# Two program-order edits in a four-layer graph kernel: block sums ahead of root products on TensorE, and an expanded weight built one stage earlier on VectorE

## The chip, the cores and the metric

The kernel runs on one core of a Trainium2 chip. The core has five engines with their own instruction streams: TensorE (PE, with its weight loads shown as PEld), VectorE (DVE), ScalarE (ACT), GpSimd (POOL) and SyncE (SP). They meet only through semaphores. Each engine runs its own stream in the order in which it is written, so an instruction that waits holds up everything behind it. The metric is the device time of one execution in microseconds (us). The kernel before takes 4126.06 us, the median of three runs (4126.05 to 4126.34).

## The reference: what is computed

The input is a table x of 100,000 nodes with 16 features, and 50,000 edges sorted by target. Four layers follow each other. Each normalises the rows of x, cuts them at zero (h), lets every edge fetch the row of h at one of its ends, turns it into a 16-number message, adds the messages up per node, and adds the result to x:

```python
h = jnp.maximum(_layernorm(x, axis=-1), 0.0)
x = x + _L2_gnn_ref(h, edge_index, edge_attr_8, ...)     # the third layer, "layer 2"

def _edgeconv(x, edge_index, edge_attr, ln_g, ln_b, We, be, Wr, bias):
    h = relu(_layernorm(x, ln_g, ln_b))
    w = (edge_attr @ We + be).reshape(-1, IN_C, HALF)
    msg = einsum('ei,eio->eo', h[src], w)
    return segment_sum(msg, dst) + h @ Wr + bias          # called once for each direction
```

Layers are counted from 0. Layer 2 is the one that has, beside the edge messages, a product of every node's own row with a 16x8 matrix (`h @ Wr`) for each of the two directions; the kernel calls it the root term. Layer 3 uses two more weight matrices, of which the kernel builds an expanded product, W4, for the node update at its very end.

## The kernel before, in words

The whole of x and of h stays in on-chip memory, 784 nodes for each of 128 partitions, in 7 chunks. Each layer has a node stage (`nodes(l)`: load the sums of the layer before, add them to x, normalise, write the rows to the node table in device memory) and an edge stage (`edges(l)`). The node stage of layer 2 is `nodes_twice`.

In an edge stage the edges lie sorted in 448 slots of 128, and eight slots make a group, so a stage has 56 groups, in 14 rounds of a ring of four. For one group g of layer 2:

- POOL gathers the source rows with eight indirect DMAs (L478) into one of four ring buffers.
- PE transposes the node rows of the root term (L615) and the gathered rows (L636). ACT applies gain, shift and relu on the way out of PSUM (L847, L855).
- PE multiplies with the expanded edge weights: two products into psX (L608) and two "late products" into psK (L584).
- PE forms the root products of up to two blocks of nodes (L625, `root_products`) in psR.
- PE forms the eight block sums of the group before, g-1: a 128x128 selection matrix times a 128x224 spread matrix for each of eight slots (L563). They are written as `upper_sums` (slots 4 to 7, then free banks of psK) and `lower_sums` (slots 0 to 3, into the banks that the late products of g have just left, so they wait for VectorE to have used those).
- DVE multiplies the four products with the edge attributes (L1257), waits for the root products of g, reduces (L1265, two instructions), spreads the messages over the 14 nodes of a block (L1197), runs a scan over the eight block sums of g-1 (L1219, `run`), and adds the root term and the bias to x (L1301, L1303, `root`). Its next instructions are the selection for g+1 (L1192) and the products of g+1.
- SP stores the scanned sums and fetches the edge records.

Three waits matter. `root_products(g)` waits for the first half of `root(g-1)` on DVE (semaphore r_added) and for ACT (r_rowsS). `upper_sums(g)` waits for `run` in group g-1 to be over (e2_run), besides older results. The reductions of g on DVE wait for the root products of g (root_s["sums"]).

In layer 0 and in layer 3, PE also runs dummy matmuls (`spin`) between the sums; in layer 2 it does not. W4 is built by eight DVE instructions from a small PE product in psR that is made at the end of layer 1's edge stage. It lies in the memory of W1, the weight of layer 1, and is first read at the end of layer 3. PE waits for it (w4_ready) before the first transpose of layer 2.

Of the kernel before, what the change touches and what calls it, by code (L numbers as in the profile page):

```python
# [72 lines left out]
def build_gnn(nc, x_in, src_in, dst_in, attr2_in, attr8_in, attr8_rev_in, ew_in, w0_in, slw_in, w1_in,  # L73
# [10 lines left out]
    with ctx:  # L84
# [176 lines left out]
        def v3(ap, f=D):  # L261
            return ap.rearrange("p (u f) -> p u f", f=f)
# [253 lines left out]
        def _(pe):  # L516
# [23 lines left out]
            def spin(n):  # L540

                for _ in range(n):
                    nc.tensor.matmul(psT[:, 256:512], ident[:, :], keep[0][:, 0:256], start=True, stop=True)  # L543

            for l in range(4):
# [13 lines left out]
                def sums_of(q, tiles):  # L559
                    par = q % 2  # L560
                    for t in tiles:
                        o = t // 2 * 512 + t % 2 * BW
                        nc.tensor.matmul(psK[:, o:o + BW], at_lo[par][:, t * P:(t + 1) * P],  # L563
                                         spread[par][:, t * BW:(t + 1) * BW], start=True, stop=True)\
                            .then_inc(e["summed"], 1)

                def sums(i, k, half, first=False):

                    q = i * RING + (k - 1)
                    if half == 0:  # L570
                        pe.wait_ge(e["spread"], q + 1)
                        pe.wait_ge(e["lo"], q + 1)
                    if not first:
                        pe.wait_ge(e["run"], q * G + (4 * half + 4 - G))
                    sums_of(q, range(4 * half, 4 * half + 4))

                def late_product(g, m):

                    s, row, high, w = parts[m]
                    if g == 1:  # L580
                        pe.wait_ge(e["used"], m + 1)
                    elif g > 1:
                        pe.wait_ge(e["run"], (g - 2) * G + 2 * (m - 1))
                    nc.tensor.matmul(psK[:, (m - 2) * 512:(m - 2) * 512 + w.shape[1]],  # L584
                                     featT[row:row + high, s * P:(s + 1) * P], w[row:row + high, :],
                                     start=True, stop=True).then_inc(e["prod"], 1)

                def upper_sums(g):

                    pe.wait_ge(e["spread"], g)  # L590
                    pe.wait_ge(e["lo"], g)
                    if g > 1:
                        pe.wait_ge(e["run"], (g - 1) * G)
                    sums_of(g - 1, range(4, 8))

                def lower_sums(g):

                    for b in range(2):
                        pe.wait_ge(e["used"], g * n + 3 + b)
                        sums_of(g - 1, (2 * b, 2 * b + 1))  # L600

                def product(i, k, m, first):
                    g = i * RING + k
                    s, row, high, w = parts[m]
                    if not first:
                        pe.wait_ge(e["used"], (g - 1) * n + (m + 1))

                    nc.tensor.matmul(psP[m % 2][:, 0:w.shape[1]], featT[row:row + high, s * P:(s + 1) * P],  # L608
                                     w[row:row + high, :],
                                     start=True, stop=True).then_inc(e["prod"], 1)  # L610

                def root_rows(i, k):
                    pe.wait_ge(root_s["rows"], i * RING + (k + 1))
                    for b in range(BLOCKS[k][1]):
                        nc.tensor.transpose(psT[:, 256 + b * P:256 + (b + 1) * P], rootH[:, b * P:(b + 1) * P],  # L615
                                            ident[:, :])

                def root_products(i, k, first):
                    g = i * RING + k
                    pe.wait_ge(root_s["rowsS"], g + 1)  # L620
                    if not first:
                        pe.wait_ge(root_s["added"], g)
                    for b in range(BLOCKS[k][1]):
                        for s in range(2):
                            kk = nc.tensor.matmul(psR[:, b * P:(b + 1) * P],  # L625
                                                  rootT[:, (2 * s + b) * P:(2 * s + b + 1) * P],
                                                  Wroot[s], start=s == 0, stop=s == 1)
                    kk.then_inc(root_s["sums"], 1)

                def group(i, k, first=False, second=False):  # L630
                    g = i * RING + k
                    if l:
                        pe.wait_ge(gath[k], i * GATHERED + (PAST_GATHERED[l] + GATHERED))
                        if l == 2:
                            root_rows(i, k)
                        nc.tensor.transpose(psT[:, (k % 2) * P:(k % 2 + 1) * P], rows[k][:, :], ident[:, :])\  # L636
                            .then_inc(e["bandT"], 1)
                        pe.wait_ge(e["bandS"], g + 1)
                        for m in range(2):
                            product(i, k, m, first)  # L640
                    if n == 4:
                        for m in range(2, 4):
                            late_product(g, m)
                        if l == 2:
                            root_products(i, k, first)
                        if not first:
                            upper_sums(g)
                        if not first:
                            lower_sums(g)
                        if l == 1:  # L650
                            spin(4)
                    elif not first:
                        sums(i, k, 0, second)
                        spin(4)
                        sums(i, k, 1, second)
                        spin(6)

                for k in range(RING):
                    group(0, k, k == 0, k == 1)
                for i in range(1, ROUNDS):  # L660
                    for k in range(RING):
                        group(i, k)
# [313 lines left out]
        def _(dve):  # L976
# [354 lines left out]
            for l in range(4):  # L1331
                nodes(l)
                if l == 0:
                    own.did(V.memset(acc[1], 0.0))
                    own.settle()
                    own.close()
                if l == 2:
                    dve.wait_ge(w4_psum, 1)
                    for v in range(8):
                        k = V.tensor_scalar(W4[:, v * 256:(v + 1) * 256].rearrange("p (k i) -> p i k", k=D),  # L1340
                                            v3(psR[:, 0:256]), rowmask[:, v:v + 1], NORM_LIN, ALU.mult, ALU.mult)
                    k.then_inc(w4_ready, 1)
                edges(l)

            def halved(c, q):
                dve.wait_ge(up["half"], c * QUADS + (q + 1))
# [62 lines left out]
```

## Time and profile before

| | |
|---|---|
| median of three runs | 4126.06 us |
| profiled execution | 4126.05 us, span 4124.3 us |
| mean granted TensorE clock | 0.736 |
| PE busy | 2355.1 us, 57% |
| DVE busy | 2868.0 us, 70% |
| ACT busy | 1201.1 us, 29% |
| POOL busy | 2738.8 us, 66% |
| layer 2 edge stage, first gather to last scan | 2412.5 to 3007.7 us |

The busy shares are means over stages with different limits; none of them says what a change in the edge stage of layer 2 is worth. In the chain that ended last, POOL has 49% and "issue" (time between POOL's gathers in which nothing is waited for) 20%, DVE 19%, PE 8%. Matmul records may be missing here and there, so a row can count fewer matmuls than were run.

### The profile page before, as it was taken

Reading aid. Unit: us, or ns where it says so; the run is one execution under the profiler, and the core shown is the slowest. Engines: PE = TensorE matmul, PEld = TensorE weight load, DVE = VectorE, ACT = ScalarE, POOL = GpSimd, SP = SyncE. Lnnn points to the kernel's source line nnn. Section 1 sums busy time; section 2 is a strip of 40 time slices with the busy share of each in tenths; the row PEclk is TensorE's granted clock in tenths of the full one; section 3 lists DMA queues with packets and bytes.
Section 4 is the critical chain, followed back from the end, with each engine's and each line's share of the span. In section 5 each row is a group of like instructions: output and inputs, shape, how many; then the busy total and the mean of one; then the engine's idle time right before and its main releaser. Section 6 shows DMA issues by size and latency. Waiting matters only on the chain.

```text
span 4124.3 us, 32712 instructions
## 1 busy us (share of the span) xinstructions
PE 2355.1 (57%) x9418; PEld 1700.1 (41%) x9418; DVE 2868.0 (70%) x4332; ACT 1201.1 (29%) x3002; POOL 2738.8 (66%) x2799
## 2 busy tenths in 40 slices
PE   2200038788700000888888037777616998969998
PEld 1100027777600000566666025555505777753333
DVE  8894026666572000999999879999876888858887
ACT  1000013333440000444443235555413433421111
POOL 3777777777777777776664047777606777747776
PEclk7555569999855555888888568888758999985656
DMA  6001013333641000233335323333642333351010
GB/s 185 9 18 62 8 41 104 106 113 105 93 131 32 5 5 7 84 99 93 92 100 87 102 71 106 113 105 106 91 136 81 111 102 102 111 87 33 20 36 27
DMA packets 200536, 321.45 MB, mean 78 GB/s; under 512 B 83898, under 2 KB 166698, under 8 KB 199971
## 3 DMA queue, kind: packets, MB, share of 16 engines
q1 hardware_dynamic: 112848, 265.61, 18.2%
q0 software_dynamic: 82368, 21.64, 9.1%
q10 hardware_dynamic: 5140, 32.09, 2.0%
q8 instruction: 76, 1.25, 0.1%
q14 instruction: 104, 0.85, 0.1%
HBM read 66.90 MB, written 252.21 MB: 77 GB/s over the span
## 4 chain that ended last, share of the span: by engine, by line
POOL 49%; issue 20%; DVE 19%; PE 8%; DMA 2%; SPq 1%; ACT 0%; POOLq 0%; DVEq 0%
POOL rows L478 31%; POOL edges_by_dst L462 9%; POOL edges_by_src L462 9%; PE psX L720 6%; DVE work L1219 5%; DVE natD L1244 3%; DVE psX L1249 3%; DVE natS L1354 2%; DMA rows<-table,rec 1%; DVE h L1105 1%; PE psK L563 1%; PE psK L700 1%; DVE psX L1102 1%; PE psK L691 1%; DVE work L1347 1%
## 5 line engine op out<-in xcount | busy, mean ns | idle before, releaser
L478 POOL DMA_INDIRECT rows<-table,rec x1792 | 1693.5, 945 | 906.2 <-issue 534.1
L563 PE MATMUL psK<-work 128*128 128x224 f32 x3584 | 902.3, 409 | 447.6 <-DVE work L1197 292.4
L563 PEld LDWEIGHTS psK<-work 128*128 128x128 f32 x3584 | 782.3, 225 | 598.9 <-issue 549.9
L1219 DVE SCALAR_TENSOR_TENSOR work<-work,keep,psK 128x224 f32<-128x224 f32 x1792 | 801.2, 447 | 113.2 <-PE psK L563 55.3
L830 ACT ACTIVATE work<-iota,rec 128x128 f32<-128x128 f32 x1792 | 546.1, 391 | 575.4 <-PE psK L563 358.0
L543 PE MATMUL psX<-keep,ident 128*128 128x256 f32 x2648 | 638.1, 389 | 0.0
L543 PEld LDWEIGHTS psX<-keep,ident 128*128 128x128 f32 x2648 | 522.8, 198 | 62.8 <-issue 1.5
L462 POOL DMA_INDIRECT edges_by_dst<-natD,pos x391 | 374.6, 958 | 184.1 <-issue 127.1
L462 POOL DMA_INDIRECT edges_by_src<-natS,pos x391 | 374.3, 957 | 127.3 <-issue 127.3
L1197 DVE TENSOR_TENSOR work<-at_hi,psX 128x1792 f32<-128x1792 f32 x224 | 452.4, 2019 | 6.2 <-ACT psX L872 0.4
L636 PE MATMUL psX<-ident,rows 128*128 128x128 f32 x168 | 51.1, 304 | 658.3 <-DMA rows<-table,rec 658.2
L509 POOL TENSOR_TENSOR work<-natS 128x512 f32<-128x512 f32 x196 | 243.3, 1257 | 152.9 <-DVE natS L1354 152.9
L850 ACT ACTIVATE natD<-psX 128x128 f32<-128x128 f32 x112 | 31.0, 277 | 1047.7 <-PE psX L636 1047.7
L720 PE MATMUL psX<-natD,work 32*128 32x512 f32 x784 | 304.0, 1037 | 18.6 <-DVE natS L1354 18.0
L1228 DVE TENSOR_TENSOR psX<-rows,rec 128x128 f32<-128x128 f32 x56 | 16.9, 302 | 424.9 <-DMA rows<-table,rec 424.8
L636 PEld LDWEIGHTS psX<-ident,rows 128*128 128x128 f32 x168 | 24.5, 146 | 683.4 <-issue 497.3
L1354 DVE TENSOR_TENSOR natS<-psX,h 128x1024 f32<-128x1024 f32 x196 | 238.7, 1218 | 73.0 <-PE psX L720 72.9
L1237 DVE TENSOR_TENSOR natD<-hats 128x128 f32<-128x128 f32 x56 | 15.9, 284 | 382.2 <-ACT hats L821 382.2
L834 ACT ACTIVATE work<-work,one 128x1024 f32<-128x1024 f32 x224 | 257.2, 1148 | 7.3
L608 PE MATMUL psX<-natD 32*128 32x512 f32 (+2 forms) x672 | 183.8, 626 | 91.2 <-ACT natD L847 49.3
L584 PE MATMUL psK<-natD 32*128 32x512 f32 (+1 forms) x448 | 170.5, 613 | 8.7 <-DVE work L1219 8.6
L615 PE MATMUL psX<-ident,natD 128*128 128x128 f32 x98 | 25.0, 328 | 244.5 <-DMA rows<-table,rec 244.3
(149 smaller groups left out, 2534.9 us busy)
## 6 DMA issues: line engine op xcount, KB each, us to landing
scan<-work SPq DMA_DIRECT2D x224, 896.0 KB
rows<-table,rec POOLq DMA_INDIRECT x1792
table<-h ACTq DMA_DIRECT2D x28, 896.0 KB, 3.6
work<-scan SPq DMA_DIRECT2D x168, 112.0 KB, 2.0
rec<-edges_by_dst SPq DMA_DIRECT2D x112, 84.0 KB
natD<-scan SPq DMA_DIRECT2D x56, 112.0 KB, 2.0
edges_by_dst<-natD,pos POOLq DMA_INDIRECT x391
edges_by_src<-natS,pos POOLq DMA_INDIRECT x391
```

Of the source, the lines that this page charges most:

```text
L462: pool.indirect_dma_start(out=rec_by[s].ap(), out_offset=bass.IndirectOffsetOnAxis(ap=pos[s][0:n, u:u + 1], axis=0), in_=nat[0:n, u * F:(u ...
L478: pool.indirect_dma_start(out=rows[k][:, u * D:(u + 1) * D], out_offset=None, in_=table.ap(), in_offset=bass.IndirectOffsetOnAxis(ap=rec[k ...
L509: nc.gpsimd.tensor_tensor(hf, w[:, :, :, 0:8], w[:, :, :, 8:16], ALU.add).then_inc(up["half"], 1)
L543: nc.tensor.matmul(psT[:, 256:512], ident[:, :], keep[0][:, 0:256], start=True, stop=True)
L563: nc.tensor.matmul(psK[:, o:o + BW], at_lo[par][:, t * P:(t + 1) * P], spread[par][:, t * BW:(t + 1) * BW], start=True, stop=True)\
L608: nc.tensor.matmul(psP[m % 2][:, 0:w.shape[1]], featT[row:row + high, s * P:(s + 1) * P], w[row:row + high, :], start=True, stop=True).the ...
L720: k = nc.tensor.matmul(psQ[q % 2][:, j * 512:(j + 1) * 512], rt[two, b * P:(b + 1) * P], W4[two, m * 512:(m + 1) * 512], start=True, stop= ...
L830: a = S.activation(at_lo[par][:, t * P:(t + 1) * P], iota1[:, :], ACT.Abs, bias=field(l, k, LO[ORDER[l]])[:, t, :])
L834: S.activation(at_lo[par], at_lo[par], ACT.Relu, scale=-1.0, bias=one[:, :]).then_inc(e["lo"], 1)
L1197: V.tensor_tensor(spread[par].rearrange("p (u c f) -> p u c f", c=BC, f=D), v3(at_hi[par][:, :], BC)[:, :, :, None].to_broadcast([P, G, BC ...
L1219: V.scalar_tensor_tensor(acc[par][:, t * BW:(t + 1) * BW], was, keep[s][:, bass.ds(q * G + t, 1)], psK[:, o:o + BW], ALU.mult, ALU.add).th ...
L1354: V.tensor_tensor(products(q)[0], psQ[q % 2].rearrange("p (u k i) -> p u k i", k=D, i=D), v3(h[:, bass.ds(c * CW + 64 * q, 64)])[:, :, Non ...
```

## The change

Both edits reorder instructions; none is added or removed. On PE, in the edge stage of layer 2, the upper half of the block sums is issued ahead of the root products instead of behind them. On DVE, the eight instructions that build W4 are issued after the edge stage of layer 1, ahead of the node stage of layer 2, instead of behind that node stage.

```diff
@@ -641,10 +641,10 @@
                     if n == 4:
                         for m in range(2, 4):
                             late_product(g, m)
+                        if not first:
+                            upper_sums(g)
                         if l == 2:
                             root_products(i, k, first)
-                        if not first:
-                            upper_sums(g)
                         if not first:
                             lower_sums(g)
@@ -1334,13 +1334,13 @@
-                if l == 2:
+                edges(l)
+                if l == 1:
                     dve.wait_ge(w4_psum, 1)
                     for v in range(8):
                         k = V.tensor_scalar(W4[:, v * 256:(v + 1) * 256].rearrange("p (k i) -> p i k", k=D),
                                             v3(psR[:, 0:256]), rowmask[:, v:v + 1], NORM_LIN, ALU.mult, ALU.mult)
                     k.then_inc(w4_ready, 1)
-                edges(l)
```

PE's stream in one group of layer 2 (a group with one block of root rows), with the semaphores that each instruction waits for. Before:

```order
L584 MATMUL psK<-natD 128x288 [waits e2_run] x2
L625 MATMUL psX<-natD 128x128 [waits r_added,r_rowsS]
L625 MATMUL psX<-natD 128x128
L563 MATMUL psK<-work 128x224 [waits e2_run,e2_lo,e2_spread]
L563 MATMUL psK<-work 128x224 x3
L563 MATMUL psK<-work 128x224 [waits e2_used]
L563 MATMUL psK<-work 128x224
L563 MATMUL psK<-work 128x224 [waits e2_used]
L563 MATMUL psK<-work 128x224
```

The same group of the changed kernel:

```order
L584 MATMUL psK<-natD 128x288 [waits e2_run] x2
L563 MATMUL psK<-work 128x224 [waits e2_run,e2_lo,e2_spread]
L563 MATMUL psK<-work 128x224 x3
L625 MATMUL psX<-natD 128x128 [waits r_added,r_rowsS]
L625 MATMUL psX<-natD 128x128
L563 MATMUL psK<-work 128x224 [waits e2_used]
L563 MATMUL psK<-work 128x224
L563 MATMUL psK<-work 128x224 [waits e2_used]
L563 MATMUL psK<-work 128x224
```

The first four L563 are the upper sums. They have moved to between the late products and the root products; the lower four stand where they stood. In three of four groups there are four L625 instead of two.

DVE's stream where the edge stage of layer 1 (L1197, L1219) gives way to the node stage of layer 2 (L1153, L1102), in the changed kernel:

```order
L1197 TENSOR_TENSOR work<-at_hi,psX 128x1792
L1219 SCALAR_TENSOR_TENSOR work<-work,keep,psK 128x224 x16
L1341 TENSOR_SCALAR natD<-psX,rowmask 128x16x16 x8
L1153 TENSOR_TENSOR x<-x,work 128x1792
L1102 TENSOR_REDUCE psX<-x 128x112
```

The L1341 row is W4. In the kernel before it is L1340, behind the last normalisation (L1182) of the node stage of layer 2 and ahead of the first selection (L1192) of its edge stage.

## Rows read from the trace of the kernel before

**Rows 1.** Stretch, length, busy PE, PEld, DVE, ACT, POOL, then granted clock, DMA, GB/s.
```profile
2430.00:2992.00 562.00, 394.91 (x1842) 317.19 (x1843) 509.56 (x982) 297.44 (x770) 411.29 (x434) 0.84 0.41 103
```

**Rows 2.** POOL's gathers and waits, 2400 to 2985 us: totals, times, longest.
```profile
L478 POOL DMA_INDIRECT rows<-table,rec x448: 940/944/1191, 2412.5 to 2972.3; - x150
POOL rows L478 <- issue: 136.2, 447, 0.3
```

**Rows 3.** Timeline of DVE, one group: start, length, instruction, idle before and releaser.
```profile
2715.97 0.41 DVE L1301 TENSOR_TENSOR x<-x,psX 128x256 f32<-128x256 f32 x1
2717.68 0.81 DVE L1257 TENSOR_TENSOR natD<-psK,rec 128x288 f32<-128x288 f32 x2
2718.99 1.42 DVE L1265 TENSOR_REDUCE psX<-natD 128x64 f32<-128x576 f32 x2 [0.50 <-PE psX L625]
2722.44 3.83 DVE L1219 SCALAR_TENSOR_TENSOR work<-work,keep,psK 128x224 f32<-128x224 f32 x8
2726.18 0.41 DVE L1301 TENSOR_TENSOR x<-x,psX 128x256 f32<-128x256 f32 x1
```

**Rows 4.** Timeline of PE, the same group.
```profile
2713.99 0.44 PE L615 MATMUL psX<-ident,natD 128*128 128x128 f32 x2 [1.80 <-DMA rows<-table,rec]
2716.02 0.86 PE L584 MATMUL psK<-natD 64*128 64x288 f32 x4
2716.81 2.07 PE L625 MATMUL psX<-natD 128*128 128x128 f32 x8
2718.67 3.73 PE L563 MATMUL psK<-work 128*128 128x224 f32 x16
```

**Rows 5.** Waits, 2424 to 3010 us: who waited for whom, total, times, longest.
```profile
PE psX L625 <- DVE x L1301: 30.4, 33, 1.6
DVE psX L1265 <- PE psX L625: 17.8, 24, 1.3
DVE work L1219 <- PE psK L563: 9.7, 13, 2.7
```

**Rows 6.** Root products' weight loads (min/median/max ns), then their group in the costliest list.
```profile
L625 PEld LDWEIGHTS psX<-natD x392: 186/333/339, 2427.7 to 2990.7; 128*128 128x128 f32 x196
L625 PEld LDWEIGHTS psX<-natD 128*128 128x128 f32 x392 | 73.8, 279 | 62.5 <-issue 53.4 <-ACT natD L855 9.0
```

**Rows 7.** Timeline of PE: root products and block sums at either level of the clock.
```profile
2447.42 1.13 PE L625 MATMUL psX<-natD 128*128 128x128 f32 x8 [0.92 <-DVE x L1301]
2448.39 3.19 PE L563 MATMUL psK<-work 128*128 128x224 f32 x16
...
2478.17 2.08 PE L625 MATMUL psX<-natD 128*128 128x128 f32 x8
...
2259.66 6.28 PE L563 MATMUL psK<-work 128*128 128x224 f32 x16 [3.38 <-DVE work L1219]
```

**Rows 8.** Timeline, first and last reduction and last scan of layer 2's edge stage.
```profile
2429.83 1.42 DVE L1265 TENSOR_REDUCE psX<-natD 128x64 f32<-128x576 f32 x2 [1.26 <-PE psX L625]
...
2992.10 1.42 DVE L1265 TENSOR_REDUCE psX<-natD 128x64 f32<-128x576 f32 x2
...
3003.89 3.83 DVE L1219 SCALAR_TENSOR_TENSOR work<-work,keep,psK 128x224 f32<-128x224 f32 x8 [2.68 <-PE psK L563]
```

**Rows 9.** Timeline of PE, a late group near the stage's end.
```profile
2976.21 0.69 PE L615 MATMUL psX<-ident,natD 128*128 128x128 f32 x2 [4.41 <-DMA rows<-table,rec]
2980.23 2.08 PE L625 MATMUL psX<-natD 128*128 128x128 f32 x8
```

**Rows 10.** Timeline around W4's new place, and around its old one.
```profile
2265.98 3.83 DVE L1219 SCALAR_TENSOR_TENSOR work<-work,keep,psK 128x224 f32<-128x224 f32 x8 [4.53 <-PE psK L563]
2284.28 2.03 DVE L1153 TENSOR_TENSOR x<-x,work 128x1792 f32<-128x1792 f32 x1 [14.47 <-DMA work<-scan]
...
2408.59 3.91 DVE L1340 TENSOR_SCALAR natD<-psX,rowmask 128x256 f32<-128x256 f32 x8
2412.51 0.94 POOL L478 DMA_INDIRECT rows<-table,rec  x1 [180.90 <-DMA table<-h]
```

## The prediction, written before the changed kernel ran

> **What bounds the kernel now.** The shares of busy time do not say it, so I went stage by stage. The busy time by stretch comes first: in the middle of layer 2's edge stage DVE is busy 509.6 of 562 us, POOL 411.3, PE 394.9, at a granted clock of 0.84 [rows 1]. DVE looks like the limit, but the waits of POOL say otherwise: it issues 448 gathers from 2412.5 to 2972.3 us, and apart from the start its only idle time is 447 pieces of "issue", 136.2 us in all, that is, it waits for no semaphore [rows 2]. So POOL runs free at (2972.3 - 2412.5) / 447 = 1.252 us for a gather, 10.02 us for a group of eight.
>
> Next the timeline of DVE for one group [rows 3]: from root term to root term it takes 2726.18 - 2715.97 = 10.21 us, of which it waited 0.50 us for the root products. Without that wait DVE needs 9.7 us. So two engines run within 0.3 us of each other: POOL sets 10.0 us and DVE would do 9.7. The PE timeline fits: PE waits 1.80 us for the gathered rows at the head of the group [rows 4]. In the whole stage DVE waited 17.8 us for root products and 9.7 us for block sums, and PE waited 30.4 us for DVE's root term ahead of its root products [rows 5]. The slack that an edit on PE may use up is thus about 0.3 us in a group, 56 times.
>
> From the first reduction of the stage (2429.83) to the last (2992.10) are 562.3 us for 55 groups, 10.22 us each; the last scan ends at 3007.7 [rows 8]. The excess over 10.02 comes at the end, where PE waited up to 4.41 us for gathered rows [rows 9].
>
> **Edit 1, PE's order in layer 2.** No instruction is added. What changes is what stands between the end of DVE's scan and the root products. Before, root products of g wait for the first root instruction of g-1 on DVE, which comes right behind the scan and lasts 0.41 us. They then run, and DVE meanwhile does the rest of the root term, the selection and the four products, 2718.49 - 2716.38 = 2.1 us [rows 3]. The root products take 1.13 us at the full clock and 2.08 us at half [rows 7], so they fit, or nearly: hence the small waits of 0 to 1.3 us. The upper sums ran behind them, under the reduction and the spreading, where nobody waited.
>
> After, PE stands at the upper sums until the scan has ended, runs them, and only then runs the root products, and DVE cannot reduce before those. Queued behind the waiting upper sums are the root products, the lower sums and the transposes of the next group; DVE waits for the first of these. This makes a loop that contains both engines, once a group: scan ends, upper sums, root products, reduction, spreading, scan.
>
> Its terms:
> - Reduction's start to the scan's end: 2722.44 + 3.83 - 2718.99 = 7.28 us [rows 3].
> - Two handoffs by semaphore. PE starts 2716.81 where its releaser ended at 2716.38 and it was otherwise busy until 2716.88, so this pair gives no number. I take 0.17 us for both together; the reduction follows the root products' end (2716.81 + 2.07 = 2718.88) by 0.11 [rows 3, 4], so the bounds are 0.1 to 0.25.
> - Upper sums, half of a group's sums: 3.19 / 2 = 1.6 us at the full clock, 6.28 / 2 = 3.14 us at half [rows 7].
> - Root products, two blocks (three groups in four): 1.13 or 2.08 us [rows 7]. For one block I take half of what scales with the count: estimates of 0.7 and 1.2 us.
> - Off for overlap: the sums start 2718.67, 0.21 us before the end of the instructions ahead of them [rows 4]. At the full clock 0.1, at half 0.2.
>
> At the full clock: 7.28 + 0.17 + 1.6 + 1.13 - 0.1 = 10.08 us, with one block 9.65, mean 9.97 us. That is POOL's own pace: no loss. At half the clock: 7.28 + 0.17 + 3.14 + 2.08 - 0.2 = 12.47, with one block 11.6, mean 12.25 us, 2.2 us above POOL's pace. So the clock decides. For the root products, the weight loads last 186 ns at the full level (2.4 GHz) and 333 ns at the lower one (1.2 GHz); the mean is 279 and the median 333, so (279 - 186) / (333 - 186) = 63% of them ran at the lower level [rows 6]. This is far more than the whole stretch shows (a clock of 0.84 is 32% of the time at half). The reason is their place: PE comes out of a wait for gathered rows, does little in the transposes and the products, and the clock has fallen by the time the root products run; in the group at 2976, behind a wait of 4.41 us, the root products took 2.08 us [rows 9]. In the changed kernel it is the upper sums that come first behind such a thin stretch (the wait for the scan instead of the wait for rows), and the root products follow. I take two parts in three at half the clock for both, close to the 63%. The loop is then 9.97 + 0.67 x (12.25 - 9.97) = 11.50 us, and DVE's wait for the root products is 11.5 - 9.7 = 1.8 us a group where it was 17.8 / 56 = 0.3.
>
> The loop is longer than POOL's 10.0 us, so POOL stops being the bound; it runs ahead until the ring of four holds it. The slow gathers at the end, 562.3 - 55 x 10.02 = 11 us, are then hidden, which is why I set the loop against 10.22 and not 10.02: 55 x 11.50 = 632.5 us in place of 562.3, +70 us. The end of the stage (last reduction to last scan, 15.6 us) keeps its form. What is saved: the 9.7 us that DVE waited for block sums, since the sums now end no later; but of these 2.7 us lie in the final group, which has no upper sums inside it to move, and the other 7 us are cover that the loop sum already leaves out. Nothing is taken off for it. Bounds of edit 1: 0 us (all at the full clock) and 55 x 12.25 - 562.3 = +111 us (all at half).
>
> The Trainium skill, "TensorE: Matmul & The Clock Gate", section "HAM oscillation — how this bites in real kernels", tells that a PE stalled between bursts falls back to the lower clock and starts every burst cold. By that rule each group would run both parts at half: 55 x 12.25, +111 us. The trace agrees in direction and not in full, with 63% where the rule would have 100%.
>
> **Edit 2, W4 on DVE.** Eight instructions, 3.91 us at 2408.59, move to behind the last scan of layer 1, which ends at 2269.8; DVE then sits idle 14.47 us for the loads of the sums [rows 10]. The loads do not depend on W4. So in the new place it costs nothing; if that cover were gone it would cost 3.9 us. In the old place it ran from 2408.59 to 2412.50, while POOL waited for the last store of the node table until 2412.51, and the first reduction of layer 2 came only at 2429.83 [rows 8]. Removing it frees nothing. PE's wait for it comes earlier and PE has nothing to do there. Edit 2: 0, bounds -0.5 to +3.9 us.
>
> **Sum.** The profiled execution took 4126.05 us, the median of the runs is 4126.06, so no correction. 4126 + 70 + 0 = 4196 us.
>
> **Rivals.**
> A. *Every group cold.* As above, 4126 + 111 = 4237 us. For it: upper sums now come straight behind the wait. Against it: in the present order 37% of the root products run at full clock although they too stand behind a thin stretch. Chance 0.10. This is the outcome that the Trainium skill's section named above would have.
> B. *The clock stays up and the loop hides under POOL.* Mean 9.97 against 10.02 us: 4126 us, within 5. It needs both parts at the full level nearly always. For it: the stretch is 68% at full clock. Against it: the 63% above. Chance 0.06, and 0.07 more for a part-way case (a third at half: 10.7 us a group, +28 us, 4154 us).
> C. *PE's gap is filled, and the kernel gets faster.* Ahead of the root products PE now idles 30.4 us for DVE's root term [rows 5]. If the upper sums were ready at that time they would fill this gap, and the waits of DVE (17.8 for root products with a clock that no longer falls, 7 for sums) would shrink by up to 10 us at the stage's end: 4116 us. It decides only if DVE's scan is over well before PE reaches the upper sums, that is, if DVE leads PE. In one group the scan was over by 2715.97 and the late products at 2716.88 [rows 3, 4]: just so here, and in groups where PE waits for L1301 it is the other way. Even then the sums add 1.6 us in front of a product for which DVE already waits. Chance 0.03.
> D. *The W4 move exposes something* (up to 3.9 us) or is a gain: inside the other cases.
>
> **How the numbers follow.** The forecast (half to four fifths at the lower clock, 55 x 11.11 to 55 x 11.79 us, or 4175 to 4212 us) has 0.74, the three rivals and the part-way case the rest. The range reaches from just above the part-way case, 4160, to 4226. This kernel's measurement can tell 0.2% (8 us) from no change. Faster: rival C, 0.03. Same: rival B, 0.06. Slower: 0.91.
>
> **What would show it.** If right: in layer 2's edge stage DVE waits about 100 us for root products (L1265 on L625) in nearly all groups; PE waits for DVE's scan at L563 and no longer for L1301; PE's wait for gathered rows is almost gone; POOL shows waits for records or rows instead of "issue" alone; the stage's reductions stand 11.5 us apart; layers 0, 1 and 3 keep their times; W4 (L1341) at about 2269.8 with DVE's idle time before L1153 shortened by the same 3.9 us. It would be wrong if the groups kept 10 us, if the lower-clock share of L563 and L625 were far from two thirds, or if another stage moved.

## The result, and the profile after

The changed kernel takes 4219.4 us in the median of four runs, against 4126.1 us for the kernel before in the same series: a ratio of 1.0229, with a 95% interval of 1.0211 to 1.0247. It is slower by 93 us; 70 were forecast. The profiled execution took 4218.45 us, its span is 4216.7 us against 4124.3.

The kernel before was run again beside each experiment; single runs of it lay between 4113 and 4129 us, and its medians were 4120.2, 4122.4 and 4123.4 us. So a few microseconds of any one profile are its own, and every ratio below is taken against the runs of the kernel before that stood beside that experiment.

First the stages. The first gather of layer 2 starts at 2412.5 us before and 2409.4 after; the last scan of layer 2 ends at 3007.7 before [rows 8] and at 3096.8 after. So the edge stage of layer 2 is 92.2 us longer. Everything ahead of it is 3.1 us shorter, everything behind it 3.3 us longer.

The page of the changed kernel, busy time, share of the span and instructions of each engine:

```profile
span 4216.7 us, 32712 instructions
PE 2432.8 (58%) x9418; PEld 1746.0 (41%) x9418; DVE 2864.7 (68%) x4332; ACT 1201.1 (28%) x3002; POOL 2737.6 (65%) x2799
```

The instruction counts are those of before. DVE, ACT and POOL have the same busy time within a few microseconds; only PE has 78 us more (2432.8 against 2355.1). The same matmuls ran, but more of them at the lower clock. The middle of the stage (length, busy PE, PEld, DVE, ACT, POOL, granted clock, DMA, GB/s), to be laid beside [rows 1]:

```profile
2430.00:3080.00 650.00, 475.18 (x1838) 366.46 (x1839) 502.24 (x978) 297.31 (x769) 407.65 (x432) 0.78 0.33 88
```

The clock fell from 0.84 to 0.78. The waits of the stage in the changed kernel (who waited for whom, total us, times, longest), beside [rows 5]; then POOL's gathers, beside [rows 2], and the reductions, from first to last start, beside [rows 8]:

```profile
PE psX L615 <- DMA rows<-table,rec: 161.9, 3, 157.2
DVE psX L1265 <- PE psX L625: 130.8, 56, 3.1
POOL rows L478 <- issue: 124.0, 405, 0.5
POOL rows L478 <- DMA rec<-edges_by_dst: 95.6, 42, 4.1
PE psK L563 <- DVE work L1219: 53.9, 43, 4.0
PE psK L563 <- ACT work L834: 15.3, 12, 1.3
L478 POOL DMA_INDIRECT rows<-table,rec x448: 938/944/1185, 2409.4 to 3051.4; - x150
L1265 DVE TENSOR_REDUCE psX<-natD x112: 750/756/761, 2426.7 to 3083.3; 128x64 f32<-128x576 f32 x112
```

DVE's wait for the root products went from 17.8 us in 24 groups to 130.8 us in all 56. PE's wait for DVE's root term (30.4 us before) is gone, and in its place PE waits for the scan. PE waits for gathered rows only three times, one of them the start of the stage: POOL is ahead, and now it is POOL that waits, 95.6 us for edge records that are fetched when DVE has spread a group. From the first reduction to that of the last group are 655.9 us instead of 562.3 (each group has two, 0.66 us apart, so 0.66 us is taken off the last start), 11.93 us a group instead of 10.22.

Two groups in the middle, from the timeline of all engines (start, length, instruction, idle before and releaser):

```profile
2740.38 3.82 DVE L1219 SCALAR_TENSOR_TENSOR work<-work,keep,psK 128x224 f32<-128x224 f32 x8
...
2744.35 3.18 PE L563 MATMUL psK<-work 128*128 128x224 f32 x8 [1.28 <-DVE work L1219]
...
2747.36 0.61 PE L625 MATMUL psX<-natD 128*128 128x128 f32 x4
2747.70 1.44 PEld L563 LDWEIGHTS psK<-work 128*128 128x128 f32 x8
2747.81 1.68 PE L563 MATMUL psK<-work 128*128 128x224 f32 x8
2748.08 1.42 DVE L1265 TENSOR_REDUCE psX<-natD 128x64 f32<-128x576 f32 x2 [1.45 <-PE psX L625]
...
2751.47 3.82 DVE L1219 SCALAR_TENSOR_TENSOR work<-work,keep,psK 128x224 f32<-128x224 f32 x8
...
2754.24 1.15 ACT L834 ACTIVATE work<-work,one 128x1024 f32<-128x1024 f32 x1
...
2755.44 3.33 PE L563 MATMUL psK<-work 128*128 128x224 f32 x8 [1.28 <-ACT work L834]
...
2758.56 1.92 PE L625 MATMUL psX<-natD 128*128 128x128 f32 x8
2760.06 1.86 PEld L563 LDWEIGHTS psK<-work 128*128 128x128 f32 x8
2760.27 2.00 PE L563 MATMUL psK<-work 128*128 128x224 f32 x8
2760.58 1.42 DVE L1265 TENSOR_REDUCE psX<-natD 128x64 f32<-128x576 f32 x2 [3.12 <-PE psX L625]
```

This is the loop of the prediction, link by link: the scan ends at 2744.20, the upper sums start 0.15 us later, the root products follow 3.01 us after that, the reduction 0.11 us after their end. Read the durations as well. The upper sums (L563 x8) take 3.18 and 3.33 us where the lower ones, the same matmuls, take 1.68 and 2.00. The upper sums run at 1.2 GHz and the lower ones behind them mostly at 2.4. The pattern repeats in every round of four groups, at the same places, to the end of the stage: in 53 of the 54 groups behind the second, 3.0 to 3.1 us lie between the start of the upper sums and that of the root products, where the run at 2.4 GHz further down has 1.54.

### The profile page after: what moved, and what is told of

It is laid out like the page before. It is cut to its first block, busy times and chain, and to the rows that moved or that the text cites. A ratio compares the mean times of both kernels' runs of the same rounds, so it can differ in the third digit from the quotient of the medians.

```text
span 4216.7 us, 32712 instructions
## 1 busy us (share of the span) xinstructions
PE 2432.8 (58%) x9418; PEld 1746.0 (41%) x9418; DVE 2864.7 (68%) x4332; ACT 1201.1 (28%) x3002; POOL 2737.6 (65%) x2799
## 3 DMA queue, kind: packets, MB, share of 16 engines
q1 hardware_dynamic: 112848, 265.61, 17.8%
## 4 chain that ended last, share of the span: by engine, by line
POOL 39%; DVE 24%; issue 19%; PE 14%; ACT 2%; DMA 1%; SPq 1%; POOLq 0%; DVEq 0%
POOL rows L478 21%; POOL edges_by_dst L462 9%; POOL edges_by_src L462 9%; DVE work L1219 8%; PE psX L720 6%; PE psK L563 5%; DVE natD L1244 3%; DVE psX L1249 3%; PE psX L625 2%; DVE natS L1354 1%; DVE psX L1265 1%; DVE h L1105 1%; ACT work L830 1%; PE psK L700 1%; DVE psX L1102 1%
## 5 line engine op out<-in xcount | busy, mean ns | idle before, releaser
L563 PE MATMUL psK<-work 128*128 128x224 f32 x3584 | 974.2, 429 | 518.3 <-DVE work L1197 292.5
L563 PEld LDWEIGHTS psK<-work 128*128 128x128 f32 x3584 | 816.0, 236 | 704.4 <-issue 646.8
L1219 DVE SCALAR_TENSOR_TENSOR work<-work,keep,psK 128x224 f32<-128x224 f32 x1792 | 800.9, 447 | 109.6 <-PE psK L563 52.1
L1197 DVE TENSOR_TENSOR work<-at_hi,psX 128x1792 f32<-128x1792 f32 x224 | 452.2, 2019 | 6.2 <-ACT psX L872 0.4
L834 ACT ACTIVATE work<-work,one 128x1024 f32<-128x1024 f32 x224 | 257.2, 1148 | 7.3
L584 PE MATMUL psK<-natD 32*128 32x512 f32 (+1 forms) x448 | 210.1, 601 | 67.0 <-DVE work L1219 66.7
L608 PE MATMUL psX<-natD 32*128 32x512 f32 (+2 forms) x672 | 173.6, 594 | 91.3 <-ACT natD L847 50.2
L1265 DVE TENSOR_REDUCE psX<-natD 128x64 f32<-128x576 f32 x112 | 79.5, 756 | 130.8 <-PE psX L625 130.8
```

What stands on the lines that cost most here:

```text
L834: S.activation(at_lo[par], at_lo[par], ACT.Relu, scale=-1.0, bias=one[:, :]).then_inc(e["lo"], 1)
L1197: V.tensor_tensor(spread[par].rearrange("p (u c f) -> p u c f", c=BC, f=D), v3(at_hi[par][:, :], BC)[:, :, :, None].to_broadcast([P, G, BC ...
L1219: V.scalar_tensor_tensor(acc[par][:, t * BW:(t + 1) * BW], was, keep[s][:, bass.ds(q * G + t, 1)], psK[:, o:o + BW], ALU.mult, ALU.add).th ...
```

## The experiments

In all tables and texts below, "a group" is the distance of the first and the last reduction of layer 2, divided by 55.

### Each edit alone

Edit 2 alone: W4 built early, PE's order as before.

```diff
-                if l == 2:
+                edges(l)
+                if l == 1:
                     dve.wait_ge(w4_psum, 1)
...
-                edges(l)
```

> Edit 2 alone (W4 built ahead of layer 2's node stage), PE's order as before. My theory: W4 is under DVE's wait for loads, so no change, 4126 us within 8. Rival (the move exposes work or changes what the first groups meet): 4130 us or more.

Measured: 4122.2 us, ratio 1.0004 (0.9994 to 1.0013). Timeline of DVE at the new place:

```profile
2265.40 3.83 DVE L1219 SCALAR_TENSOR_TENSOR work<-work,keep,psK 128x224 f32<-128x224 f32 x8 [1.87 <-PE psK L563]
2269.15 3.90 DVE L1341 TENSOR_SCALAR natD<-psX,rowmask 128x256 f32<-128x256 f32 x8
2283.73 2.02 DVE L1153 TENSOR_TENSOR x<-x,work 128x1792 f32<-128x1792 f32 x1 [10.68 <-DMA work<-scan]
```

The 3.9 us of W4 came out of the idle time ahead of the first addition: 14.47 us before [rows 10], 10.68 now. The addition starts 14.5 us after the end of the scan in both. Edit 2 costs nothing and gains nothing.

Edit 1 alone: the upper sums first, W4 at its old place.

```diff
                             late_product(g, m)
+                        if not first:
+                            upper_sums(g)
                         if l == 2:
                             root_products(i, k, first)
-                        if not first:
-                            upper_sums(g)
```

> Edit 1 alone (upper sums ahead of the root products), W4 where it was. My theory: the whole loss, 4219 us within 8, with layer 2's reductions 11.9 us apart. Rival (part of the loss comes from W4 or from both together): clearly below 4210 us.

Measured: 4218.7 us, ratio 1.0241 (1.0224 to 1.0259), 11.92 us a group. The whole loss belongs to this edit.

### Is it the number of sums ahead, or the wait for the scan?

Two or three of the four upper sums go ahead of the root products; the wait for the scan stays where the change put it.

```diff
-                def upper_sums(g):
+                def upper_sums(g, tiles=range(4, 8)):
...
-                    sums_of(g - 1, range(4, 8))
+                    sums_of(g - 1, tiles)
...
                         if not first:
-                            upper_sums(g)
+                            upper_sums(g, range(4, 6) if l == 2 else range(4, 8))
                         if l == 2:
                             root_products(i, k, first)
+                            if not first:
+                                upper_sums(g, range(6, 8))
```

> The changed kernel with two of the four upper sums ahead of the root products and two behind them. My theory: the loop shortens by the two sums at the lower clock, 11.93 - 1.57 = 10.4 us a group, so 55 x (10.4 - 10.22) = +10 us: 4130 to 4155 us. Rival (what costs is that PE must wait for the end of the scan before the root products, however much comes between): within 25 us of the changed kernel, above 4190 us.

> The changed kernel with three of the four upper sums ahead of the root products, one behind. My theory, by 0.78 us for a sum at 1.2 GHz: 11.92 - 0.78 = 11.15 us a group, 55 x (11.15 - 10.22) = +51 us, 4165 to 4185 us. Rival (the loss is a threshold: it appears only when a certain pattern of the clock locks in): either near 4127 us or near 4219 us.

| sums ahead of the root products | time, us | a group, us |
|---|---|---|
| 0 (before) | 4126.1 | 10.22 |
| 2 | 4126.8, ratio 1.0015 (1.0005 to 1.0024) | 10.28 |
| 3 | 4169.9, ratio 1.0118 (1.0101 to 1.0135) | 11.08 |
| 4 (the change) | 4219.4, ratio 1.0229 (1.0211 to 1.0247) | 11.93 |

The third sum adds 0.80 us a group and the fourth 0.85, so the length of what stands ahead counts. The wait for the scan alone costs next to nothing at POOL's pace: with two sums it was there and the kernel lost 0.15%, or 6.6 us beside the 4120.2 us of the kernel before in that series. That is at the low end of what was expected (4 to 29 us more than 4126). And there is no jump; the loss grows by the sum.

These steps look like the 6.28 / 8 = 0.785 us of one sum at 1.2 GHz [rows 7], but they are not made that way. From the third sum to the fourth, the time from the start of the sums ahead to the start of the root products rose by 1.05 us, from 2.03 on average to 3.08, since with three sums these ran at the lower clock in 27 of 54 groups and not in 53; the root products became shorter, from 1.57 to 1.39 us. The step is the net of both. So the number of sums also moves the places at which the clock falls, and the table gives no price of one sum by itself.

### Is the clock needed for the loss?

The changed kernel with dummy matmuls in layer 2, in PSUM that nobody reads at that time. So that this holds, PE also waits for ACT to have copied the root rows out (`rowsS`) ahead of the dummies, which is earlier in its stream than before. Nothing else is changed, and all the work is done.

```diff
                             product(i, k, m, first)
+                        if l == 2:
+                            pe.wait_ge(root_s["rowsS"], g + 1)
+                            spin(2)
...
                             late_product(g, m)
+                        if l == 2:
+                            pe.wait_ge(root_s["rowsS"], g + 1)
+                            spin(3)
                         if not first:
                             upper_sums(g)
...
                             lower_sums(g)
+                        if l == 2:
+                            spin(1)
```

> The changed kernel with dummy matmuls of 128x256 in layer 2 (one behind the lower sums, two ahead of and three behind the late products), which only keep PE busy; the product order is unchanged. My theory: the loss needs the lower clock. At 2.4 GHz the loop of scan, upper sums, root products, reduction, spreading is about 10.0 us, so layer 2 returns to POOL's pace: 4125 to 4145 us. Rival (the order costs the same at any clock, by PE standing behind the scan's semaphore or by ACT's selection arriving late): 4180 us or more.

Measured: 4125.8 us, ratio 1.0014 (1.0004 to 1.0023), 10.18 us a group. The middle of the stage (columns as above), the loads of the root products' weights (min/median/max ns), and PE's timeline in one group:

```profile
2452.00:2941.00 489.00, 437.39 (x2217) 343.82 (x2216) 450.30 (x873) 264.39 (x685) 369.82 (x392) 1.00 0.37 106
L625 PEld LDWEIGHTS psX<-natD x392: 190/192/192, 2430.2 to 2990.7; 128*128 128x128 f32 x196
2710.11 1.56 PE L543 MATMUL psX<-keep,ident 128*128 128x256 f32 x6
2711.51 1.70 PE L563 MATMUL psK<-work 128*128 128x224 f32 x8
2713.04 1.05 PE L625 MATMUL psX<-natD 128*128 128x128 f32 x8
2713.93 1.68 PE L563 MATMUL psK<-work 128*128 128x224 f32 x8
```

The granted clock is 1.00 in this stretch. The upper sums take 1.70 us instead of 3.2, the root products 1.05. PE does more work and the kernel is 93 us faster than the changed one, back within 0.14% of the kernel before, with the changed order still in place. At POOL's pace the order alone is not what costs; it costs by putting 1.2 GHz matmuls into the loop.

### Which engine was the bound, before and after?

POOL's part of layer 2 is cut from eight gathers a group to seven, in the kernel before, in the changed one, and in both with dummy matmuls. These kernels leave out an eighth of the gathers (the first slot of each group keeps old rows), so their output is not that of the reference, and only their time is of use. The counts of the gathers' semaphore, not shown, follow.

```diff
-                    for u in range(G):
+                    for u in range(1 if l == 2 else 0, G):
                         pool.indirect_dma_start(
...
```

> The kernel before with seven of eight gathers in layer 2 (the first slot of each group keeps old rows, so POOL does less and the output differs). My theory: POOL was the bound, so its pace of 8.8 us is no longer reached and DVE's own 9.7 to 9.9 us a group shows: 55 x 9.8 = 539 us in place of 562, about 4097 to 4105 us. Rival (DVE or the loop through PE was the bound before already): unchanged, 4115 us or more.

> The changed kernel with seven of eight gathers in layer 2 (first slot of each group left out). My theory: the bound has moved from POOL to the loop of DVE and PE, so nothing changes: 4219 us within 8. Rival (POOL's waits for edge records or the gathers still set the pace): 10 us or more faster than the changed kernel.

> The changed kernel with the dummy matmuls and with seven of eight gathers in layer 2 (first slot of each group left out). It lays bare the loop at 2.4 GHz, which POOL hid. My theory: 9.97 to 10.15 us a group, so 548 to 558 us and 4112 to 4124 us, slower than the kernel before with the same seven gathers. Rival (at the full clock the upper sums add nothing to the loop): as fast as that one, within 5 us of it.

Without fewer gathers, the order of before with dummy matmuls (three behind the lower sums, one ahead of the root products); then with both:

> The kernel before with dummy matmuls of 128x256 in layer 2 (three behind the lower sums, one ahead of the root products), order unchanged. My theory: POOL still sets 10.02 us a group and the slow gathers the end, so at most the small waits of DVE go: 0 to 4 us faster than before, 4118 to 4124 us beside a before of 4122. Rival (the lower clock costs the kernel before as well, in its full loop): 10 us or more faster.

> The kernel before with the dummy matmuls and with seven of eight gathers in layer 2 (first slot of each group left out). With seven gathers alone DVE took 10.17 us a group, since it waited for block sums in place of root products. If that second limit is the lower clock: 9.65 to 9.8 us a group, 531 to 539 us, about 4096 to 4103 us, and the difference to the changed order with the same treatment (9.97 us, 548 us) is what the order costs at 2.4 GHz. Rival (sums are late for another reason, such as ACT's selection): 10 us a group or more, 4110 us or more.

| order of PE | clock in the stage, from 2450 us on | gathers | time, us | ratio to before | a group, us |
|---|---|---|---|---|---|
| before | 0.84 | 8 | 4126.1 | 1 | 10.22 |
| before | 0.84 | 7 | 4121.7 | 0.9998 (0.9988 to 1.0008) | 10.17 |
| before, dummies | 0.95 | 8 | 4119.7 | 0.9993 (0.9984 to 1.0002) | 10.13 |
| before, dummies | 1.00 | 7 | 4087.4 | 0.9917 (0.9902 to 0.9932) | 9.56 |
| changed | 0.79 | 8 | 4219.4 | 1.0229 (1.0211 to 1.0247) | 11.93 |
| changed | 0.79 | 7 | 4215.1 | 1.0222 (1.0205 to 1.0239) | 11.93 |
| changed, dummies | 1.00 | 8 | 4125.8 | 1.0014 (1.0004 to 1.0023) | 10.18 |
| changed, dummies | 1.00 | 7 | 4112.3 | 0.9976 (0.9966 to 0.9985) | 9.97 |

The changed kernel does not care about POOL: 11.93 us with seven gathers. With the full clock and POOL out of the way, its loop takes 9.97 us. I had expected that run to be slower than the kernel before with seven gathers; it was faster (4112.3 against 4121.7 us), because that one still ran at a clock of 0.84. The fair partner is the order of before with both treatments, and it takes 9.56 us, less than the 9.65 to 9.8 expected. So the order itself costs 0.41 us a group at 2.4 GHz, which POOL's 10.02 us hides. The 9.56 us are DVE's own pace: from 2450 to 2920 us of that run it waits for nothing. Its stretch there (columns as above):

```profile
2450.00:2920.00 470.00, 380.33 (x2041) 313.50 (x2042) 452.92 (x880) 264.63 (x685) 332.56 (x354) 1.00 0.39 112
```

The first two rows of the table overturned part of my reading. I had expected the kernel before to fall to 9.7 to 9.9 us with seven gathers, since "POOL sets the pace". It stayed at 10.17 us. The waits in that run, 2450 to 2940 us, then DVE's and PE's timeline in one group:

```profile
POOL rows L479 <- DMA rec<-edges_by_dst: 68.6, 38, 4.4
DVE work L1221 <- PE psK L564: 24.1, 24, 1.3
DVE psX L1267 <- PE psX L626: 2.3, 12, 0.2
...
2700.99 1.42 DVE L1267 TENSOR_REDUCE psX<-natD 128x64 f32<-128x576 f32 x2
2702.45 2.02 DVE L1199 TENSOR_TENSOR work<-at_hi,psX 128x1792 f32<-128x1792 f32 x1
2705.29 3.83 DVE L1221 SCALAR_TENSOR_TENSOR work<-work,keep,psK 128x224 f32<-128x224 f32 x8 [0.82 <-PE psK L564]
...
2696.64 0.75 PE L585 MATMUL psK<-natD 64*128 64x288 f32 x2 [0.22 <-DVE work L1221]
2699.00 1.20 PE L626 MATMUL psX<-natD 128*128 128x128 f32 x4 [1.61 <-DVE x L1303]
2699.99 5.26 PE L564 MATMUL psK<-work 128*128 128x224 f32 x16
```

(The lines stand one or two lower in this kernel: L1267 is the reduction, L1221 the scan, L564 the sums.) Now POOL waits for records, DVE hardly waits for root products, but its scan waits for the block sums, which took 5.26 us where the full clock needs 3.19 [rows 7]. So a second loop lay just under POOL's pace in the kernel before: root term, root products, all eight sums, scan. It is also one with the lower clock in it. Only when both limits are taken away, POOL's eighth gather and the lower clock, does the stage run at 9.56 us and the kernel gain 0.83%, some 35 us. Either alone brings nothing that stands clear of the noise.

No version here beats the kernel before: with all eight gathers, the dummies give 0.9993, whose interval holds 1.

## Why the prediction was right or wrong, point by point

- *Where the loss arises.* Right. It is all in layer 2's edge stage, and all from the order of PE. The chain of scan, upper sums, root products, reduction, spreading is the one measured, link by link.
- *The fixed terms.* Nearly right. From the reduction to the scan's end it was 7.22 us, not 7.28. The two handoffs, taken at 0.17 with bounds 0.1 to 0.25, were 0.15 + 0.11 us, at the upper bound, and 0.31 us with dummy matmuls, outside it. At the full clock the sum gave 9.97 us a group and the run showed 9.97, but that these agree to the last digit is luck. Apart from the first distance of the stage, 8.29 us, which has no scan in it, the groups stood 10.11 us (two blocks) and 9.69 us (one block) apart, against 10.08 and 9.65 in the sum; the longer handoffs and the shorter root products (1.05 and 0.61 us, not 1.13 and 0.7) nearly cancelled.
- *The clock share of the upper sums.* This is the step that failed, a term that was mis-sized. I took two parts in three at half the clock for the upper sums and for the root products, from the 63% that the root products showed before. For the root products the share holds: their weight loads average 284 ns in the changed kernel, (284 - 186) / (333 - 186) = 67%. The upper sums, however, ran at half the clock in 53 of the 54 groups behind the second. The terms, as means of these 54 groups:

  | term, us a group | in the sum | measured |
  |---|---|---|
  | upper sums, to the start of the root products | 2.46 | 3.08 |
  | root products | 1.58 | 1.39 |
  | two handoffs | 0.17 | 0.25 |
  | reduction's start to the scan's end | 7.28 | 7.22 |
  | the loop | 11.50 | 11.93 |

  In the sum, the first line is 1.6 + 0.67 x 1.54 less 0.17 for the overlap; the second is the mean of 1.13 + 0.67 x 0.95 (three groups in four) and 0.7 + 0.67 x 0.5.

  The upper sums were thus priced about 0.6 us a group too low, some 33 us in the stage, and the root products 0.2 us too high, some 11 us the other way. Together with the small terms this gives the 23 us by which the stage (655.9 us) exceeded its forecast (632.5). I had named the reason, that the upper sums are the first dense work behind a thin stretch, and had set "close to the 63%" all the same. That figure came from groups paced by POOL, 10.02 us apart, and nothing in the rows of before shows that it holds in a longer loop with another wait in it. The total of 93 us is nearer to the forecast than the term was, because the root products erred the other way.
- *Rival A, every group cold* (12.25 us a group, 4237 us). Its half about the upper sums came true, its half about the root products did not: those of two blocks ran at the lower clock in 27 of 40 groups, those of one block nearly always at the full one (0.61 us). The time lies between forecast and rival. The Trainium skill's page "TensorE: Matmul & The Clock Gate" tells in "HAM oscillation — how this bites in real kernels" of a kernel whose TensorE waits for a DMA between its bursts and starts every burst cold. Here the wait is for DVE's scan; the trace agrees for the first matmuls of the burst (3.18 and 3.33 us), and the clock came back within the burst (lower sums at 1.68 and 2.00).
- *The change of bound.* Half right. After the change, POOL is not the bound, as the run with seven gathers shows. Before the change, POOL was not the only bound: the loop through the block sums allowed no less than 10.17 us at the clock that it had. The 9.7 us that I gave DVE "without that wait" is close to DVE's own pace (9.56), but it left out the block sums: the wait for them (9.7 us in the whole stage [rows 5]) grew to 24.1 us in the stretch shown once POOL let DVE go faster. This did not enter the sum, since both lie below the new loop.
- *The tail hidden by POOL's lead.* Right: the pattern of DVE's distances holds to the end of the stage, where before the last ones stretched. (The longest wait for rows there was 4.6 us, in the group ahead of the one shown in [rows 9].)
- *Rival B, same time.* It needed the full clock nearly always. The run with dummy matmuls is that case made real: 4125.8 us.
- *Rival C, faster by filling PE's gap.* The gap of 30.4 us for DVE's root term did vanish, but a wait of 53.9 us for the scan took its place, and DVE's wait grew sevenfold.
- *Edit 2.* Right, 0 us.
- *What I had not seen.* In 12 groups the profile names ACT's selection (L834) and not the scan as the upper sums' last releaser. It costs nothing: in all 54 groups behind the second, these included, the upper sums began 0.15 us after the scan's end. In the group shown above the scan ended at 2755.29 and PE began at 2755.44.

## What to carry to other kernels

Before moving an instruction on one engine, write down the loop that runs through both engines once per iteration and put the moved instruction into it or out of it: here matmuls of 1.5 us at 2.4 GHz and 3.1 us at 1.2 GHz went from beside the loop into it. Price what goes into the loop at the clock that holds at that place, not at the stage's mean; here the first matmuls behind the wait were the dear ones. And an engine that never waits may hide a second limit just below its own pace: here removing either alone showed nothing.

## What the runs showed that I had not expected

- Dummy matmuls took the granted clock of the stage from 0.79 to 1.00 and the kernel from 4219 to 4126 us, although PE became busier (437 of 489 us against 475 of 650). Six of 128x256 a group were enough here.
- With the kernel's clock free to fall, the changed order settled in a pattern that repeated in each round of four groups, the distances of PE's transposes being 11.1, 12.8, 11.4 and 12.5 us again and again. In the kernel before, paced by POOL, no such repetition was to be seen.
- The third and the fourth sum moved into the loop cost 0.80 and 0.85 us a group, close to the 0.785 us of one sum at 1.2 GHz, but as the net of a longer stretch of sums and shorter root products; the first two together cost 0.06, under POOL's pace.
- With three sums ahead, the groups showed no pattern that repeated in each round as it did with four, and the loss was still about half. Why the clock falls at the same places with four, and how much of the 93 us hangs on that, was not tried.
